# Reordering values, scores, heads and exponents by batch, one power for the head factor, and tiles of their own for the last batches

### What does this kernel compute?

```python
# per head: D from the gates, max_log_D its row maximum
C = qk * D
normalizer = maximum(abs(C.sum(-1, keepdims=True)), exp(-max_log_D))
h = einsum('bhst,bhtd->bhsd', C / (normalizer + EPS), vh)
mu = h.mean(-1, keepdims=True)
var = ((h - mu) ** 2).mean(-1, keepdims=True)
hn = (h - mu) * rsqrt(var + EPS) * ln_scale
...
gate = bitlinear(x, w_gate)            # act_quant(x) @ weight_quant(w).T
up = bitlinear(x, w_up)
intermediate = silu(gate) * up
return h_bitlinear(intermediate, w_down)   # act_quant(fwht(x)) @ weight_quant(w).T
```

### What was edited?

The batch loop's queues are put in another order: TensorE does the four value groups of a batch, the next batch's scores, one exponent, the head tile and then the other three exponents, and ScalarE follows that order. The head factor becomes one power: with D the normalizer plus epsilon, the two factors 1/D and (var/D^2 + eps)^-1/2 are the same as (var + eps D^2)^-1/2, and the head matrix has one more column, the negative sum. The third weight's absolute sum goes from ScalarE to DVE, and its floor comes before the last batch's copy. The first batch's gate product stands among the last batch's values. In the late batches the transform, the integers and the down product get other PSUM tiles, the last batch's maximum is taken in two halves, and its rounding is split between ScalarE and DVE.

```diff
+
+
+        def had_at(b):
+            return pair[1] if b == LAST - 1 else pair[3]
+
+        def ints_at(b):
+            return (bank[4] if b < LATE else bank[0]).bitcast(BF16)
+
+        def down_at(b):
+            return (bank[5] if b < LATE else bank[1] if b < LAST else bank[2])[:, 0:E]
+
+        last_ints = bank[5].bitcast(BF16), bank[4].bitcast(BF16)
         late_tokens = gate2[0].bitcast(BF16)[:, 0:E]
         groups = [(b, j) for b in range(B) for j in range(NJ)]
...
                 exps(1, j)
-            abs_sum(2)
-            for b in range(B):
-                for j in range(NJ):
-                    if b + 2 < B:
+            for j in range(NJ):
+                exps(2, j)
+            act.wait_ge(qtd_ok, 1)
+            head_pairs(4, 6)
+            for b in range(1, LAST):
+                evacuate(b)
+                if b + 2 < B:
+                    exps(b + 2, 0)
+                square(b)
+                if b + 2 < B:
+                    for j in range(1, NJ):
                         exps(b + 2, j)
-                    if j == NJ - 1 and b > 0:
-                        evacuate(b)
-                if b > 0:
-                    square(b)
-                if b < 2:
-                    act.wait_ge(qtd_ok, 1)
-                    head_pairs(4 + 2 * b, 6 + 2 * b)
-                if b >= 2:
+                if b == 1:
+                    head_pairs(6, 8)
+                else:
                     n = (b - 2) // 2
                     (floor_weight if b % 2 else round_weight)(n)
+            floor_weight(2)
+            evacuate(LAST)
 
             def silu(b):
...
+            square(LAST)
+            for i in range(-2, B - 1):
                 if NJ <= i + 3 < B:
                     tokens(i + 3, late_tokens)
                 if 0 <= i - 1:
-                    after(act, down_ok, i - 1)
-                    for n, (lo, hi) in enumerate(cuts(i - 1)):
-                        act.wait_ge(hqtp_ok, i + n)
-                        nc.scalar.activation(hqt[:, P * lo:P * hi], ints2[n][:, P * lo:P * hi], ACT.Copy,
-                                             bias=QB - 1, scale=-1.0).then_inc(hqt_ok, 1)
+                    restored(i - 1)
+                if i >= NJ + 1:
+                    channels(i + 1, 0)
+                    channels(i + 1, 1)
                 if i + 3 < B:
                     silu(i + 3)
-                if 0 <= i < B - 1:
-                    rounded(i, 0)
-                if 0 <= i + 1 < B:
+                if 0 <= i:
+                    rounded(i)
+                if 0 <= i + 1 and i < NJ + 1:
                     channels(i + 1, 0)
                     channels(i + 1, 1)
-                if 0 <= i < B - 1:
-                    clipped(i, 0)
-                elif i == B - 1:
-                    for n in range(len(cuts(i))):
-                        rounded(i, n)
-                        clipped(i, n)
+                if 0 <= i:
+                    clipped(i)
+            restored(LAST - 1)
+            last_half()
+            act.wait_ge(hqtp_ok, B)
+            nc.scalar.activation(last_hqt[:, 0:512], last_ints[0][:, 0:512], ACT.Copy, bias=QB - 1, scale=-1.0
...
                 pool.wait_ge(hvr_ok, b + 1)
                 after(pool, hout_ok, b - 1)
-                nc.gpsimd.tensor_scalar(small[:, u, 5, :], small[:, u, 4, :], 1.0 / DH, EPS_M, ALU.mult,
-                                        ALU.add).then_inc(hve_ok, 1)
-                pool.wait_ge(hve_ok, b + 1)
-                nc.gpsimd.tensor_tensor(small[:, u, 6, :], small[:, u, 5, :], mhalf[:, :], ALU.pow
-                                        ).then_inc(hrs_ok, 1)
-                pool.wait_ge(hrs_ok, b + 1)
-                nc.gpsimd.tensor_tensor(small[:, u, 7, :], small[:, u, 6, :], small[:, u, 1, :], ALU.mult
+                nc.gpsimd.tensor_tensor(small[:, u, 7, :], small[:, u, 4, :], mhalf[:, :], ALU.pow
...
             for b in range(B + 2):
+                if 0 <= b - 2 < B - 2:
+                    rstd_ffn(b - 2)
                 if 0 <= b - 1 < B - 1:
                     head_factor(b - 1)
-                if 0 <= b - 2 < B - 2:
-                    rstd_ffn(b - 2)
 
             for b in range(B):
...
             def weight_total():
                 pe.wait_ge(pool_const, 1)
-                pe.wait_ge(wabs_ok, 3)
+                pe.wait_ge(wabs_ok, 2)
+                pe.wait_ge(wabsd_ok, 1)
                 pe.wait_ge(hsq_ok, 1)
                 pe.wait_ge(hn_ok, 1)
...
                 exponent(n)
-            for b in range(1, B):
+            for b in range(1, LAST):
                 for j in range(NJ):
                     values(b, j)
-                    if b + 2 < B:
-                        exponent(NJ * (b + 2) + j)
-                if b + 1 < B:
-                    scores(b + 1)
+                scores(b + 1)
+                if b + 2 < B:
+                    exponent(NJ * (b + 2))
                 if b == 1:
                     weight_total()
-                if b < B - 1:
-                    natural(b)
+                natural(b)
+                if b + 2 < B:
+                    for j in range(1, NJ):
+                        exponent(NJ * (b + 2) + j)
 
             def transposed(b, half):
                 if half == 0:
                     pe.wait_ge(bf3_ok, 2 * (b + 1))
-                    after(pe, hqt_ok, b - 1)
+                    after(pe, hqt_ok, min(b - 1, LATE))
                 else:
                     pe.wait_ge(bf3d_ok, 2 * (b + 1))
-                    after(pe, outb_ok, b - 1)
+                    after(pe, outb_ok, min(b - 1, LATE))
                 for k in range(4 * half, 4 * half + 4):
                     last = nc.tensor.transpose(tr2[:, P * k:P * k + P], bf3[:, P * k:P * k + P], ident[:, :])
...
@@ -744,44 +780,79 @@
                 product_half(b, 1, hf)
 
             def hadamard(b):
-                after(pe, hq_ok, b)
+                if b == LAST - 1:
+                    pe.wait_ge(inter_ok, B)
+                else:
+                    after(pe, hq_ok, min(b, LAST - 1))
...
+                pe.wait_ge(hqi_ok, b + 1)
+                for k in range(IC):
+                    last = nc.tensor.transpose(ints_at(b)[:, P * k:P * k + P], hqi[:, P * k:P * k + P], identb[:, :])
+                last.then_inc(hqtp_ok, 1)
+
...
+                else:
+                    pe.wait_ge(silu_ok, 2 * B)
                 pe.wait_ge(wq_ok, 3)
-                for n, (lo, hi) in enumerate(cuts(b)):
-                    pe.wait_ge(hqt_ok, b + 1 + n)
-                    for k in range(lo, hi):
-                        last = nc.tensor.matmul(tr2[:, 512:512 + E], hqt[:, P * k:P * k + P],
-                                                wq[2][:, E * k:E * k + E], start=(k == 0), stop=(k == IC - 1))
+                lhs = last_hqt if b == LAST else hqt
+                order = list(range(IC // 2, IC)) + list(range(IC // 2)) if b == LAST else list(range(IC))
+                for i, k in enumerate(order):
+                    if b == LAST and k == IC // 2:
+                        pe.wait_ge(last_hqt_ok, 1)
+                    elif k == 0:
+                        pe.wait_ge(hqt_ok, b + 1)
+                    last = nc.tensor.matmul(down_at(b), lhs[:, P * k:P * k + P], wq[2][:, E * k:E * k + E],
+                                            start=(i == 0), stop=(i == IC - 1))
                 last.then_inc(down_ok, 1)
 
-            pe.wait_ge(identb_ok, 1)
-            pe.wait_ge(c_ok, NG)
+            for j in range(NJ):
+                values(LAST, j)
+                if j < 2:
+                    if j == 0:
+                        pe.wait_ge(xqt_ok, 1)
+                    product_half(0, 0, j)
+            natural(LAST)
+            for hf in range(2):
+                product_half(0, 1, hf)
+
             pe.wait_ge(exp_ok, NG)
-            for i in range(-3, B + 1):
+            for i in range(-2, B):
                 if NJ <= i + 3 < B:
                     pe.wait_ge(silu_ok, 2 * (i + 3))
                     tokens(i + 3, late_tokens)
-                if 0 <= i < B:
+                if 0 <= i:
...
                     gate_product(i + 3)
-                if i == -3:
-                    natural(B - 1)
-                if 0 <= i - 1:
+                if 0 <= i - 1 and i < NJ + 1:
                     down(i - 1)
                 for hf in range(2):
                     if i + 3 < B:
                         up_product(i + 3, hf)
                     if 0 <= i + 1 < B:
                         transposed(i + 1, hf)
+                if NJ + 1 <= i < LAST:
+                    down(i - 1)
+            down(LAST - 1)
+            last_ints_transposed()
+            down(LAST)
 
 
...
-                                                   in1=enm[:, b, :], op0=ALU.mult, op1=ALU.max).then_inc(den_ok, 1)
+                    nc.vector.scalar_tensor_tensor(out=sm[:, 0, :], in0=hn[:, u, :, DH], scalar=EPS_M,
```

(176 more changed lines are left out.)

15 lines of the change are left out of this document (3 added, 12 removed).

### What does the profiler show before the change?

The page is one execution under the profiler, slowest core; times in us unless marked ns, Lnnn a source line. Parts: engine busy times, 40 slices in busy tenths (PEclk is TensorE's granted clock), DMA queues, the critical chain, the costliest instruction groups (busy, mean ns, idle before and its releaser), DMA issues.

```text
span 170.7 us, 3311 instructions
## 1 busy us (share of the span) xinstructions
PE 125.9 (74%) x1148; PEld 78.9 (46%) x1161; DVE 129.0 (76%) x357; ACT 104.3 (61%) x153; POOL 72.1 (42%) x95
## 2 busy tenths in 40 slices
PE   6999998859897976973908596840697887766753
PEld 2467466313452442541503284720675674665631
DVE  6792833440989999989919999999979999996311
ACT  7405954998568778566294226713356788666780
POOL 7160350043063936548384485484335364362000
PEclk9999999999999999999675869998589999999995
DMA  5999981000000000000000000000000000000000
GB/s 139 399 415 405 290 98 16 0 6 0 2 4 0 0 4 0 2 4 0 2 0 0 0 0 4 0 2 0 31 0 31 6 31 0 31 33 4 31 31 31
DMA packets 3508, 8.74 MB, mean 51 GB/s; under 512 B 824, under 2 KB 2408, under 8 KB 2852
## 3 DMA queue, kind: packets, MB, share of 16 engines
q1 hardware_dynamic: 2724, 4.99, 9.2%
q10 hardware_dynamic: 576, 3.42, 5.8%
q0 software_dynamic: 192, 0.12, 0.6%
HBM read 6.89 MB, written 1.05 MB: 47 GB/s over the span
## 4 chain that ended last, share of the span: by engine, by line
DVE 36%; PE 26%; issue 11%; POOL 10%; ACT 9%; DMA 5%; SPq 0%; DVEq 0%; ACTq 0%; POOLq 0%
POOL small L525 7%; PE pair L751 5%; DMA ctxt<-ctxt_in_dram 5%; DVE cmat L296 4%; DVE ftiny L1006 4%; DVE qt L984 4%; DVE cmat L877 3%; DVE cmat L992 3%; DVE dt L296 2%; PE pair L724 2%; PE bank L581 2%; PE bank L638 2%; PE bank L731 2%; PE pair L773 2%; PE pair L619 2%
## 5 line engine op out<-in xcount | busy, mean ns | idle before, releaser
L877 DVE TENSOR_TENSOR cmat<-bank,dt 128x512 f32<-128x512 f32 x32 | 20.3, 685 | 9.1 <-ACT dt L405 8.3
L731 PE MATMUL bank<-wq,xqt 128*128 128x512 bf16 x58 | 18.6, 439 | 8.3 <-ACT wf L438 4.8
L525 POOL TENSOR_TENSOR small<-small,mhalf 128x16 f32<-128x16 f32 x8 | 23.3, 2918 | 0.7
L296 POOL TENSOR_TENSOR cmat<-cmat 128x256 f32<-128x256 f32 x16 | 15.1, 965 | 18.9 <-DVE cmat L992 18.9
L405 ACT ACTIVATE dt<-pair 128x512 f32<-128x512 f32 x32 | 18.2, 599 | 6.2 <-PE pair L619 3.3
L751 PE MATMUL pair<-second,dt 128*128 128x128 f32 x128 | 17.9, 299 | 1.8 <-ACT dt L444 1.8
L724 PE MATMUL pair<-first,dt 128*128 128x128 f32 x64 | 11.0, 301 | 10.6 <-DVE outb L1028 9.7
L751 PEld LDWEIGHTS pair<-second,dt 128*128 128x128 f32 x128 | 16.9, 213 | 2.3 <-ACT dt L451 1.9
L522 POOL TENSOR_SCALAR small<-small 128x16 f32<-128x16 f32 x8 | 1.9, 236 | 37.3 <-DVE small L908 37.3
L296 POOL TENSOR_TENSOR dt<-cmat 128x256 f32<-128x256 f32 x16 | 13.3, 854 | 9.9 <-PE pair L724 9.7
L647 PE MATMUL pair<-cmat,vaug 128*32 128x128 f32 x256 | 13.4, 291 | 4.6 <-DVE cmat L877 3.7
(11 more groups left out here) (126 smaller groups left out, 282.0 us busy)
## 6 DMA issues: line engine op xcount, KB each, us to landing
vaug<-ctx_in_dram SPq DMA_DIRECT2D x1, 1095.5 KB, 9.9
x<-x_in_dram SPq DMA_DIRECT2D x2, 512.0 KB, 5.7
ctxt<-ctxt_in_dram SPq DMA_DIRECT2D x1, 1024.0 KB, 8.4
wf<-wg_in_dram ACTq DMA_DIRECT2D x1, 1024.0 KB, 6.8
wf<-wu_in_dram ACTq DMA_DIRECT2D x1, 1024.0 KB, 9.7
wf<-wd_in_dram ACTq DMA_DIRECT2D x1, 1024.0 KB, 16.1
out_dram<-outb SPq DMA_DIRECT2D x8, 128.0 KB, 1.9
grhs<-indb SPq DMA_DIRECT2D x1, 384.0 KB
```

Of the source, the lines that this page charges most:

```text
L296: eng.tensor_tensor(d4[:, m, :, :], s4[:, 0, :, :], s4[:, 1, :, :], op).then_inc(done, 1)
L525: nc.gpsimd.tensor_tensor(small[:, u, 6, :], small[:, u, 5, :], mhalf[:, :], ALU.pow).then_inc(hrs_ok, 1)
L731: last = nc.tensor.matmul((gate2, up2)[n][hf][:, :], xqt[:, b, c, :], wq[n][:, I * c + 512 * hf:I * c + 512 * hf + 512], start=(c == 0), s ...
L877: nc.vector.tensor_tensor(cmat[:, j, :], qk_bank[j][:, :], dt_[:, (NJ * b + j) % (2 * NJ), :], ALU.mult).then_inc(c_ok, 1)
```

### How long did it take before?

| | us |
|---|---|
| time, median of 3 runs (lowest to highest) | 173.68 (172.13 to 174.26) |
| the profiled execution: its own time | 172.52 |
| the profiled execution: span of the profile | 170.7 |
| busy in the span: PE | 125.9 |
| busy in the span: DVE | 129.0 |
| busy in the span: ACT (ScalarE) | 104.3 |
| busy in the span: POOL | 72.1 |

### What was predicted before the run?

The prediction took a DVE-POOL ring to bound the attention loop, with DVE nearly full; loop, start, transition and end savings summed to about 11.5 us off 173.68, giving 162.2 us, 8 times in 10 between 157.5 and 168.0.

### Faster or slower?

New time over old: 0.913, so faster.

The changed kernel takes 158.15 us (157.73 to 159.7, 4 runs) against 173.88 (172.13 to 174.26, 4 runs): the ratio is 0.913, 95% interval 0.904 to 0.922. The profiled span went from 170.7 to 156.2 us.

What follows compares the result with a forecast made beforehand.

Steps and rivals of the forecast that it cites:

- the rival that the head factor does: Theory B, attention loop: the gain is mainly the head factor; undoing it loses 5 us or more, above 163 us; no chance given.
- The start: Start of the attention loop: ScalarE loses one absolute sum (1.91 us) and the next batch's scores come earlier; about 2 us.
- The loop: Attention loop: scaling, closing product and two of seven small DVE operations leave the ring; about 0.5 us a turn, 2.5 us.
- The stated limit: Attention loop: DVE is already busy 13.93 of 15 us, so not much more than 0.5 us of a turn can go.
- a ring of DVE and POOL: Attention loop: head steps release POOL's power, whose end releases the next batch's steps; one turn takes about 7.2 us.
- The transition: Around the last batch: earlier floor, first gate product and silu no longer waiting for last head tiles; 3 to 4 us.
- The row at 90.27 us: Transition: said to be when DVE, waiting while ScalarE works off its queue before the first silu, finally multiplies.
- The middle: From about 100 to 150 us: DVE has the same work and nearly no idle time, so nothing comes back.
- The end: Last transposes with own tiles start about 2.5 us earlier, last rounding split over ScalarE and VectorE; 3 to 4 us.
- The way to a slower end: Values, scores, head tiles ahead of exponents starve ScalarE, then DVE, 1.2 us in six batches; transition and end return 3: 178 us.

### Why was the prediction right, and which term was too small?

The prediction said 162.2 us, a gain of about 11.5 us; the measured time is 158.15 us, inside the range of 157.5 to 168.0 but 4 us below the forecast and 0.65 us from its edge. The medians are 15.7 us apart, the two profiled executions 14.5 us; only the latter can be taken apart by stages.

**The main cause of the measured outcome** is four separate savings around a middle of the feed-forward loop that did not change. Between the two profiled executions, 4.82 us lie at the start of the attention loop (fourth weighting of batch 0 to the first of batch 2), 2.12 us in its turns (to the first weighting of batch 7), 3.42 us at the transition (to the first product with silu) and 3.92 us at the end (from the seventh maximum on); the long middle gave 0.12 us. Undone one by one, each part of the change lengthened its own stretch, and the time by 5.4 us (queue order of TensorE and ScalarE), 4.0 (late tiles with the halved maximum and the split rounding), 4.3 (transition), 3.7 (head factor) and 2.9 (absolute sum; 2.5 without its longest execution). Each of these is a bundle of moves that was undone as one. No single one carries the gain, and the rival that the head factor does is refuted by 161.86 us with it undone, of 173.88 before.

**The start: forecast about 2 us, measured 4.82. This is the mis-sized term.** The prediction counted ScalarE's absolute sum (1.91 us) and gave the order little. TensorE's timeline, from batch 1's first values to batch 2's scores, first before, then after:

```profile
37.60 0.43 PE L647 MATMUL pair<-cmat,vaug 128*32 128x128 f32 x8
...
37.96 0.39 PE L626 MATMUL pair<-cmask,identb 128*128 128x512 bf16 x1
...
38.19 0.38 PE L629 MATMUL pair<-grhs,glhs 128*128 128x512 bf16 x1
...
41.49 1.15 PE L638 MATMUL bank<-qblk,ctxt 32*128 32x256 f32 x16
```

```profile
36.15 1.08 PE L681 MATMUL pair<-cmat,vaug 128*32 128x128 f32 x32
37.16 1.15 PE L672 MATMUL pair<-qblk,ctxt 32*128 32x256 f32 x16
```

Before, TensorE needed 3.89 us from these values (37.60 us) to the scores (41.49), because each of the four value groups had a pair of exponent products behind it, paced by ScalarE; after, it needed 1.01 us (36.15 to 37.16). That is 2.88 us. The earlier exponentials gave 1.45 us (37.60 to 36.15). Another 0.59 us came because DVE now weights once before it takes the weight total, which it waited for before; no run undid this move. DVE's one long wait ahead of batch 2's first weighting (us in all, times, longest) fell accordingly:

```profile
DVE wmean L862 <- PE pair L691: 6.7, 1, 6.7
```

```profile
DVE cmat L951 <- PE pair L672: 2.5, 1, 2.5
```

Putting the old order back in batch 1 alone lengthened this stretch by 2.68 us.

**The loop: forecast about 0.5 us a turn and 2.5 us in all, measured 0.42 us a turn over five turns and 2.12 us in all.** The stated limit held: DVE is busy 14.85 of 15 us after. But the prediction put this gain to the head factor alone. With the old order put back the same stretch took 35.19 us, and with the old head factor 36.20, against 35.17 before and 33.05 after: either of the two is enough to hold the turns at their old length. The old order does it by scores that come late. The old head factor does it by a ring of DVE and POOL, but not quite the one that the prediction named: with it put back, DVE waited 2.1 us in three turns for the layer norm's power, which stood behind the head factor in POOL's queue, and had about 0.95 us more work. In the changed kernel the layer norm's power stands ahead. Undone singly the parts therefore add up to more than the whole, and a part's price measured alone must not be summed.

**The transition: forecast 3 to 4 us, measured 3.42.** With the floor, the squares and the gate product put back the stretch went from 7.77 to 10.74 us. The row at 90.27 us that the prediction took for DVE's first product is the second; the first began at 89.66. In the changed kernel's profile DVE's first product waits 0.74 us for TensorE, whose granted clock was 0.71 from 75.0 to 79.2 us. In two runs that left the transition alone (the old order put back, the absolute sum put back on ScalarE) the clock was 1.00 and 0.95 in that part and the stretch took 6.94 and 6.93 us, so this saving varies by about 0.8 us with the clock.

**The middle: forecast nothing, measured 0.12 us.** DVE had the same work.

**The end: forecast 3 to 4 us, measured 3.92.** With the shared tiles, the whole maximum and ScalarE's rounding put back the stretch took 16.22 us, as before (16.23). The forecast that the last transposes would start about 2.5 us earlier held: they began 2.57 us after the seventh maximum before and 0.13 us after it now. The last transform products began 3.94 us after that maximum before and 1.93 now, so 2.01 of the 3.92 us lie ahead of them and 1.91 behind.

**The way to a slower end did not come.** It was that values, scores and head tiles ahead of the exponents would starve ScalarE and then DVE. DVE's waits for ScalarE's exponentials over the whole span (us in all, times, longest), before and after:

```profile
DVE cmat L877 <- ACT dt L405: 8.3, 6, 2.9
```

```profile
DVE cmat L951 <- ACT dt L424: 6.3, 6, 2.2
```

They fell by 2.0 us. Exponents are made two batches ahead, so they could stand back, while the scores are needed next.

### What carries over to other kernels?

Order a queue by when its result is needed: work for two batches ahead, put between the steps of this one, delayed the scores that DVE waits for next by 2.9 us at the start. Before crediting a gain to one link of a ring, ask what else holds the turn at the same length; here two limits lay about a microsecond apart (35.19 and 36.20 us over five turns), and only removing both paid. Stages whose limits differ (start, turns, transition, end) can be summed, as their marks in the traces show: 14.40 of the 14.5 us between the two spans.

### What was not expected of the hardware?

The power on POOL took 3.44 us instead of 2.91 in the three cases in which DVE's quantisation of a weight (2,048 bf16 elements, 0.69 us) began just ahead of it, as here in the kernel after:

```profile
57.48 0.69 DVE L943 TENSOR_SCALAR wq<-wneg 128x2048 bf16<-128x2048 bf16 x1
57.49 3.44 POOL L560 TENSOR_TENSOR small<-small,mhalf 128x16 f32<-128x16 f32 x1
```

Where the power had begun first (63.10 us in the kernel before, 2.92 us long), the same quantisation at 63.32 us took its usual 0.68 us, and the power was not longer. With the old queue around the last batch put back, a quantisation began 2.39 us into a power (80.18 and 77.79 us), and that power took 3.12 us. The Trainium skill, "SBUF — State Buffer", section "Who interferes with whom", says that a VectorE instruction such as `tensor_scalar` in a two-port mode and a GpSimd instruction contend for a shared pair of ports, and that the later one blocks until the first ends. Where DVE came first the trace agrees in part: a block to the end of the quantisation would be 0.68 us, and the power was 0.53 us longer. Where POOL came first the trace shows no block of DVE, and there the measurement decides; no row shows in which mode the quantisation ran.
